# A three-layer dynamic-filter stack: TensorE's order in convolution tiles, and VectorE's wait for the residual sum in the third layer

## The chip, the cores and the metric

The kernel runs on one core of one Trainium2 chip. The metric is the device time of one execution in microseconds (us), the median of several runs. The engines are TensorE (PE in the rows, PEld its weight loads), VectorE (DVE), ScalarE (ACT), GpSimd (POOL) and SyncE (SP), which issues the DMAs here.

## The reference, cut to what matters

The input is 16 images of 64 channels and 192 x 192 pixels in fp32. Three dynamic-filter layers (DDF) run one after the other on each image; each multiplies nine shifted copies of its input by a channel filter `cf` (one number per channel and tap) and a spatial filter `sf` (one number per pixel and tap), and adds the nine products:

```python
out = 0
for t in range(9):
    u, v = t // 3, t % 3
    out = out + xp[:, :, u:u+H, v:v+W] * cf[:, :, t, None, None] * sf[:, t:t+1, :, :]
```

`sf` is a 1x1 convolution of the layer's input to nine taps, with the mean over the taps taken off and divided by their standard deviation. `cf` comes from the mean of the layer's input over all pixels, through a small two-layer network. Layer 1 (L0) goes on with a leaky ReLU, a 3x3 convolution from 64 to 64 channels, a bias and the residual `x + out`. Layers 2 and 3 (L1) are two such DDF layers with a ReLU between them, and again a residual: `y + out`, where y is what layer 1 gave.

## The kernel before

The upper and the lower half of an image stand on partitions 0 to 63 and 64 to 127, so all 128 partitions work. Each half is cut into 24 tiles of 4 rows (768 pixels a partition). A loop over the images has a body of 72 tiles, three layers of 24; `ddf` is 0, 1 or 2 for layers 1, 2 and 3, and `i` is the tile.

Work on a tile goes through nine positions (`pos`), one for each tap. At each, TensorE spreads the tap's spatial filter from rows to all channels of its half (L1027, two matmuls) into one of two PSUM buffers, `spread`, and VectorE multiplies the shifted image by the channel filter and the spread filter (L907, the product). TensorE's spread of position p waits until the product of position p - 2 has freed the buffer (L1016). GpSimd adds products to a tile's sum in `prod` (L497). In layer 1 and in the first three tiles of layer 2 (`alone` tiles) it makes six additions, and VectorE adds two more taps itself (L819). In the other tiles GpSimd makes five additions, and TensorE adds the rest in PSUM (`acc`): two more products at positions 1 to 4 of the next tile, and GpSimd's finished sum at positions 5 and 6 (L1003), for which it waits (L1047). In layer 3 the residual y is added too: `kept` holds y's tile, of which TensorE adds one half at position 4 (L1044) and GpSimd the other, as a sixth, half-size addition (L478).

The products of a tile lie in slots of `prod`. Before VectorE writes a slot, `freed` (L253) says how many of GpSimd's additions must be done; the additions are counted in `sum_step`. For each slot it looks in the list `taken` of the slots that the tile before gave to GpSimd. A product that goes to no slot (tap 0, which starts a sum, tap 8, which starts `acc` in PSUM, and taps 1 and 3 of an `alone` tile) has the slot None, and in the list of a layer-3 tile the residual also stands as None, in the last place.

The spatial filters of tile n + 2 and n + 3 are prepared during tile n, as a chain of small steps over the engines: on TensorE `filt` (L977, the 1x1 convolution), `variance` (L983), `take_high` (L987) and `take_middle` (L992), with ScalarE's squares, logarithms and rounding and VectorE's `normalise` (L735) between them, and DMAs that place the result.

The 3x3 convolution of layer 1 runs as 24 groups, one in each tile from the fourth of layer 1 to the third of layer 2 (the convolution tiles). A group is nine pieces of matmuls (L1076): six blocks, which contract over 128 partitions, and three "half rows", which contract over 64 and are called quarters in the change's words. A table, `by_tap` (L1100), says after which position's spread which pieces are issued. The first piece waits until VectorE has stored the group before (L844, issued after the product of position 0), and the last gives VectorE the next one to store.

The order of all this is written out by hand: each engine runs its own loop, in program order, and semaphores hold it where it must wait.

Of the kernel before, what the change touches and what calls it, by code (L numbers as in the profile page):

```python
# [95 lines left out]
def ddf_stack_kernel(nc, x, wspatial_in, bspatial_in, w1_in, b1_in, w2_in, tabs_in, wconv_in, bconv_in,  # L96
# [3 lines left out]
    with ctx:  # L100
# [130 lines left out]
        def alone(ddf, i):  # L231

            return ddf == 0 or (ddf == 1 and i < EARLY)
# [5 lines left out]
        def adds(ddf, i):  # L239

            return ADDED[0] if alone(ddf, i) else ADDED[ddf]
# [10 lines left out]
        def freed(im, ddf, i, slot):  # L252

            last = (ddf, i - 1) if i else ((ddf - 1) % DDFS, TILES - 1)
            taken = [None if tap == RESIDUAL else (SLOTS_0 if alone(*last) else SLOTS)[tap] for tap in adds(*last)]
            return added(im, ddf, i) - len(taken) + taken.index(slot) + 1 if slot in taken else None

        def convolved(im, t):

# [697 lines left out]
        def _(pe):  # L957
# [124 lines left out]
            def image_body(im, more, first_only=False):  # L1082
# [14 lines left out]
                        mm.then_inc(conv_ready, 1)  # L1097

                whole = [(odd, v) for odd in range(2) for v in range(3)] + [("half rows", v) for v in range(3)]
                by_tap = {2: whole[0:2], 3: whole[2:3], 4: whole[3:5], 5: whole[5:6], 6: whole[6:7], 7: whole[7:9]}  # L1100

                def step(im, ddf, i, par, last_of=None):
                    n = im * PER_IMAGE + ddf * TILES + i
                    second, third = ahead(ddf, i, 2, more), ahead(ddf, i, 3, more)
                    for pos, tap in enumerate(order(ddf, i)):
                        hidden_of = None
                        if ddf == 2 and more and (i, tap) == (CF_STEP, CF_TAP):
                            hidden_of = (im + 1) * DDFS
                        if (ddf, i) == SPLIT and tap == 1:
                            hidden_of = im * DDFS + 1  # L1110
                        spread_filter(im, ddf, i, par, pos, tap, im * DDFS + ddf if i == 0 and ddf != 1 else None,
                                      hidden_of)
                        if pos == 0 and second:
                            variance(n + 2)
                        if last_of is not None:
                            accumulate(last_of, 2, TILES - 1, 1, pos)
                        if ddf and i > 0 and not alone(ddf, i - 1):
                            accumulate(im, ddf, i - 1, 1 - par, pos)
                        if pos == 5 and second:
                            take_high(n + 2)  # L1120
                        if pos == 7 and second:
                            take_middle(n + 2)
                        if pos == 7 and third:
                            to_ddf, to = third
                            if to_ddf == 1:
                                pe.wait_ge(conv_stored, convolved(im, place(1, to)))
                            if ddf == 1 and to_ddf == 2:
                                pe.wait_ge(tile_done, finished(im, 1) + (to - START) % TILES + 1)
                            if ddf == 2 and to_ddf == 0:
                                pe.wait_ge(x_summed, (im + 1) * PIECES + to // 2 + 1)  # L1130
                            filt(n + 3, to_ddf, to)
                        if pos in by_tap and (ddf == 0 and i >= 3 or ddf == 1 and i < EARLY):
                            group((ddf * TILES + i - 2) % GROUPS, by_tap[pos])
# [108 lines left out]
```

## Time and profile before

| | us |
|---|---|
| median of 3 runs | 14316.27 |
| lowest, highest | 14305.85, 14319.36 |
| the profiled execution | 14327.62 |
| its span, first to last instruction | 14325.8 |

The page of the profiled execution gives the engines' busy time and its share of the span: PE 12095.1 (84%), DVE 12013.8 (84%), POOL 11820.6 (83%), ACT 4510.4 (31%). The mean granted clock of TensorE is 0.893 of full speed. So three engines are about equally busy over the whole, and which one sets the pace has to be read layer by layer. An image takes about 891 us of the span; the page's shares are means over its three layers. In a timeline a merged row (x3, x5) stands for that many instructions of one kind in a row, with the time from the first start to the last end; the bracket at its end is the idle time of the engine before it and what ended it.

### The profile page before, as it was taken

What the parts mean: (1) busy time and instruction counts of PE and PEld (TensorE: products, weight loads), DVE (VectorE), ACT (ScalarE), POOL (GpSimd) and SP (SyncE); (2) the same over time, 40 slices, a digit from 0 to 9 for tenths busy, and PEclk for the clock granted to TensorE, in tenths of its full rate; (3) what the DMA queues carried; (4) which work ended last, traced back from release to release, by engine and by line L of the source; (5) the groups of instructions that cost most, each with busy time, mean ns of one, the idle gap of its engine ahead of it and who ended that gap; (6) DMA issues with size and microseconds to landing.
All of it is one profiled execution on the core that took longest, in us unless ns stands there. A gap on an engine that the chain in (4) does not pass through costs nothing.

```text
span 14325.8 us, 242631 instructions
## 1 busy us (share of the span) xinstructions
PE 12095.1 (84%) x63291; PEld 4306.3 (30%) x63291; DVE 12013.8 (84%) x14542; ACT 4510.4 (31%) x12561; POOL 11820.6 (83%) x6584
## 2 busy tenths in 40 slices
PE   6888888888888888888888888888888888888888
PEld 2322323223232332323323233232332323323233
DVE  7879788797887978879788797887978879788897
ACT  2333323333233332333323333233332333323332
POOL 6878888788887887878888788787888878878887
PEclk9989989898898988989889898898988989889898
DMA  3232422323223242232422324223242232423322
GB/s 68 70 90 52 103 51 73 86 53 101 53 74 85 53 102 50 74 85 55 102 49 76 83 55 101 49 77 81 55 103 49 79 79 55 103 48 82 77 58 75
DMA packets 1188989, 1044.36 MB, mean 73 GB/s; under 512 B 345026, under 2 KB 1088834, under 8 KB 1187522
## 3 DMA queue, kind: packets, MB, share of 16 engines
q1 hardware_dynamic: 1187522, 1027.43, 28.2%
q8 instruction: 599, 9.81, 0.3%
q14 instruction: 868, 7.11, 0.2%
HBM read 401.05 MB, written 471.86 MB: 61 GB/s over the span
## 4 chain that ended last, share of the span: by engine, by line
issue 49%; PE 24%; POOL 16%; DVE 8%; POOLq 2%; DVEq 1%; ACT 0%; SPq 0%; DMA 0%; ACTq 0%
POOL prod L497 13%; PE acc L1076 9%; PE acc L1003 7%; PE spread L1027 5%; DVE prod L907 3%; POOL prod L478 3%; DVE img_a L844 2%; POOLq L492 1%; DVE spread L907 1%; PE p_chain L977 1%; DVE acc L907 1%; DVE prod L819 1%; PE p_norm L992 0%; PE p_norm L987 0%; DVEq L894 0%
## 5 line engine op out<-in xcount | busy, mean ns | idle before, releaser
L497 POOL TENSOR_TENSOR prod<-prod 128x768 f32<-128x768 f32 x6192 | 11438.0, 1850 | 2464.6 <-DVE prod L907 960.9
L907 DVE SCALAR_TENSOR_TENSOR prod<-img_a,cf,spread 128x768 f32<-128x768 f32 x5600 | 5457.7, 1009 | 564.1 <-PE spread L1027 510.5
L1027 PE MATMUL spread<-filters,wcopy 54*128 54x384 bf16 x20736 | 3634.3, 354 | 1695.9 <-DVE prod L907 1299.5
L1003 PE MATMUL acc<-prod,ident 128*128 128x384 f32 x8640 | 4381.8, 593 | 68.1 <-POOL prod L497 34.6
L907 DVE SCALAR_TENSOR_TENSOR prod<-img_b,cf,spread 128x768 f32<-128x768 f32 x3072 | 3025.3, 1011 | 1331.3 <-PE spread L1027 662.8
L1076 PE MATMUL acc<-img_b,wconv 128*64 128x384 f32 (+1 forms) x19200 | 3067.7, 524 | 326.0 <-DVE img_a L844 319.3
L1027 PEld LDWEIGHTS spread<-filters,wcopy 54*128 54x128 bf16 x20736 | 980.0, 94 | 6685.8 <-DVE prod L907 3725.0
L1003 PEld LDWEIGHTS acc<-prod,ident 128*128 128x128 f32 x8640 | 1419.1, 206 | 936.0 <-issue 799.2
L537 ACT ACTIVATE parts<-p_norm 128x192 bf16<-128x192 f32 x1152 | 380.1, 330 | 3377.5 <-PE p_norm L987 3377.1
L532 ACT ACTIVATE parts<-p_norm 128x192 bf16<-128x192 f32 x1152 | 380.4, 330 | 3226.0 <-DVE p_norm L735 3217.0
L1076 PEld LDWEIGHTS acc<-img_b,wconv 128*64 128x64 f32 (+1 forms) x19200 | 924.6, 142 | 1290.7 <-issue 1229.3
L907 DVE SCALAR_TENSOR_TENSOR spread<-img_a,cf,spread 128x768 f32<-128x768 f32 x864 | 878.1, 1016 | 84.3 <-PE spread L1027 76.9
L520 ACT ACTIVATE rstd<-p_chain,masks 128x192 f32<-128x192 f32 x1152 | 482.2, 419 | 1426.5 <-PE p_chain L983 1426.5
L819 DVE TENSOR_TENSOR prod<-prod,spread 128x768 f32<-128x768 f32 x832 | 793.2, 953 | 28.6
L983 PE MATMUL p_chain<-squares,wvar 128*128 128x192 f32 x2304 | 725.0, 398 | 76.1 <-ACT squares L513 75.8
L524 ACT ACTIVATE rstd<-rstd,masks 128x192 f32<-128x192 f32 x1152 | 523.9, 455 | 37.7
L735 DVE SCALAR_TENSOR_TENSOR p_norm<-p_chain,bcol,rstd 128x192 f32<-128x192 f32 x1152 | 484.0, 420 | 45.4 <-issue 44.4
L513 ACT ACTIVATE squares<-p_chain,bcol 128x192 f32<-128x192 f32 x1152 | 484.3, 420 | 52.1 <-PE p_chain L977 51.5
L983 PEld LDWEIGHTS p_chain<-squares,wvar 128*128 128x128 f32 x2304 | 363.1, 198 | 343.2 <-ACT squares L513 192.9
L844 DVE SCALAR_TENSOR_TENSOR img_a<-acc,bconv,img_a 128x384 f32<-128x384 f32 (+1 forms) x800 | 440.5, 595 | 0.0
L522 ACT ACTIVATE rstd<-rstd 128x192 f32<-128x192 f32 x1152 | 418.6, 363 | 36.5
L977 PE MATMUL p_chain<-img_a,wfilt 128*32 128x192 f32 x6144 | 426.6, 351 | 4.1 <-ACT img_a L547 4.1
(94 smaller groups left out, 5858.5 us busy)
## 6 DMA issues: line engine op xcount, KB each, us to landing
parts_dram<-parts SPq DMA_DIRECT2D x1152, 144.0 KB, 1.8
img_b<-result SPq DMA_DIRECT2D x1536, 96.0 KB, 2.2
y_dram<-img_a SPq DMA_DIRECT2D x384, 384.0 KB, 2.6
kept<-y_dram SPq DMA_DIRECT2D x384, 384.0 KB, 3.3
result_dram<-result SPq DMA_DIRECT2D x768, 192.0 KB, 2.7
img_a<-in_x SPq DMA_DIRECT2D x330, 384.0 KB, 5.5
filters<-parts_dram SPq DMA_DIRECT2D x2304, 40.5 KB
img_a<-in_x SPq DMA_DIRECT2D x30, 432.0 KB, 5.4
```

What stands on the lines that cost most here:

```text
L497: nc.gpsimd.tensor_tensor(out=total, in0=total, in1=prod[:, (SLOTS_0 if own else SLOTS)[tap], :], op=ALU.add).then_inc(sum_step, 1)
L513: nc.scalar.activation(squares[:], p_filt, ACT.Square, bias=bcol[:, ddf:ddf + 1]).then_inc(squares_ready, 1)
L524: nc.scalar.activation(rstd[:], rstd[:], ACT.Ln, bias=masks[:, 2:3]).then_inc(inv_step, 1)
L735: nc.vector.scalar_tensor_tensor(out=normed, in0=p_filt, scalar=bcol[:, ddf:ddf + 1], in1=rstd[:], op0=ALU.add, op1=ALU.mult).then_inc(nor ...
L819: nc.vector.tensor_tensor(out=flat(dst), in0=flat(prod[:, slot, :]), in1=psum_rows(spread[buf]), op=ALU.add).then_inc(pair_ready, 1)
L844: op = nc.vector.scalar_tensor_tensor(out=y, in0=part, scalar=bconv[:, 0:1], in1=y, op0=ALU.add, op1=ALU.add)
L907: nc.vector.scalar_tensor_tensor(out=dst, in0=patch, scalar=cf[:, min(ddf, 1), tap:tap + 1], in1=psum_rows(spread[buf]), op0=ALU.mult, op1 ...
L977: mm = nc.tensor.matmul(flat(p_chain[q, 0:W]), lhsT=wfilt[:, ddf, :], rhs=rows(source[ddf], place(ddf, i) * ROWS + row + 1, 1, 1), start=T ...
L983: nc.tensor.matmul(p_var, lhsT=wvar[:], rhs=squares[:], start=True, stop=True).then_inc(var_ready, 1)
L1003: return nc.tensor.matmul(psum_rows(acc, 2 * chunk, 2), lhsT=ident[:], rhs=flat(prod[:, slot, chunk * CHUNK:(chunk + 1) * CHUNK]), start=F ...
L1027: mm = nc.tensor.matmul(psum_rows(spread[(par + pos) % 2], 2 * chunk, 2), lhsT=wcopy[c, tap, :], rhs=flat(filters[c, par, :]), start=True, ...
L1076: mm = nc.tensor.matmul(psum_rows(acc[m], 2 * odd + j, count), lhsT=weights, rhs=rows(img_b[rows_in], at, count, v), start=(kind != "half ...
```

## The change

`freed` no longer looks up the slot None, so a product that goes to no slot gets no count and waits for none of GpSimd's additions. The table `by_tap` issues three blocks after position 2, one after 3, two after 4, none after 5, and all three half-row pieces after 6 (before: 2, 1, 2, 1, 1, and 2 after position 7). In `alone` tiles `variance` moves from position 0 to position 1 and `filt` from position 7 to position 8.

```diff
-            return added(im, ddf, i) - len(taken) + taken.index(slot) + 1 if slot in taken else None
+            return added(im, ddf, i) - len(taken) + taken.index(slot) + 1 if slot is not None and slot in taken else None
...
-                by_tap = {2: whole[0:2], 3: whole[2:3], 4: whole[3:5], 5: whole[5:6], 6: whole[6:7], 7: whole[7:9]}
+                by_tap = {2: whole[0:3], 3: whole[3:4], 4: whole[4:6], 6: whole[6:9]}
...
-                        if pos == 0 and second:
+                        if pos == (1 if alone(ddf, i) else 0) and second:
                             variance(n + 2)
...
-                        if pos == 7 and third:
+                        if pos == (8 if alone(ddf, i) else 7) and third:
```

VectorE at the joint of the first two tiles of layer 3, before: the last product of the first tile (into `acc`) and the first two of the second. L882 is the wait for GpSimd's additions, L894 the wait for the spread.

```order
L907 SCALAR_TENSOR_TENSOR acc<-img_b,cf,spread 128x4x192
L882 ISA
L894 ISA
L907 SCALAR_TENSOR_TENSOR prod<-img_b,cf,spread 128x768
L882 ISA
L894 ISA
L907 SCALAR_TENSOR_TENSOR prod<-img_b,cf,spread 128x768
```

The same place after:

```order
L907 SCALAR_TENSOR_TENSOR acc<-img_b,cf,spread 128x4x192
L894 ISA
L907 SCALAR_TENSOR_TENSOR prod<-img_b,cf,spread 128x768
L882 ISA
L894 ISA
L907 SCALAR_TENSOR_TENSOR prod<-img_b,cf,spread 128x768
```

The tile's first product has lost its wait for GpSimd; the second keeps its own, for the first addition of the tile before.

TensorE in a convolution tile of layer 1 before, from the spread of position 2 to that of position 4; L1089 and L1091 are the waits for VectorE's store and for the input rows.

```order
L1027 MATMUL spread<-filters,wcopy 128x2x192 x2
L1089 ISA
L1091 ISA x2
L1076 MATMUL acc<-img_b,wconv 64x2x192 x4
L1016 ISA
L1018 ISA
L1027 MATMUL spread<-filters,wcopy 128x2x192 x2
L1076 MATMUL acc<-img_b,wconv 64x2x192 x2
L1016 ISA
L1027 MATMUL spread<-filters,wcopy 128x2x192 x2
```

The same place after:

```order
L1027 MATMUL spread<-filters,wcopy 128x2x192 x2
L1089 ISA
L1091 ISA x2
L1076 MATMUL acc<-img_b,wconv 64x2x192 x6
L1016 ISA
L1018 ISA
L1027 MATMUL spread<-filters,wcopy 128x2x192 x2
L1076 MATMUL acc<-img_b,wconv 64x2x192 x2
L1016 ISA
L1027 MATMUL spread<-filters,wcopy 128x2x192 x2
```

Three blocks (x6) instead of two stand between the spreads of positions 2 and 3.

TensorE at the end of a convolution tile before, from the spread of position 6 to that of position 8:

```order
L1027 MATMUL spread<-filters,wcopy 128x2x192 x2
L1076 MATMUL acc<-img_b,wconv 64x2x192 x4
L1016 ISA
L1027 MATMUL spread<-filters,wcopy 128x2x192 x2
L991 ISA
L992 MATMUL p_norm<-parts,minus 128x192
L974 ISA
L977 MATMUL p_chain<-img_a,wfilt 32x192 x4
L1076 MATMUL acc<-img_b,wconv 64x2x192 x8
L1016 ISA
L1027 MATMUL spread<-filters,wcopy 128x2x192 x2
```

And after, from the spread of position 6 to `filt`:

```order
L1027 MATMUL spread<-filters,wcopy 128x2x192 x2
L1076 MATMUL acc<-img_b,wconv 64x2x192 x12
L1016 ISA
L1027 MATMUL spread<-filters,wcopy 128x2x192 x2
L991 ISA
L992 MATMUL p_norm<-parts,minus 128x192
L1016 ISA
L1027 MATMUL spread<-filters,wcopy 128x2x192 x2
L974 ISA
L977 MATMUL p_chain<-img_a,wfilt 32x192 x4
```

All three half-row pieces now stand before the spread of position 7, and between the spreads of positions 7 and 8 only `take_middle` is left; `filt` follows the spread of position 8. The orders of ScalarE, GpSimd and SyncE are the same in both kernels.

## Rows read from the trace of the kernel before

**Rows 1.** the page, costliest groups: count, busy us, mean ns, idle before it and its releaser
```profile
L497 POOL TENSOR_TENSOR prod<-prod 128x768 f32<-128x768 f32 x6192 | 11438.0, 1850 | 2464.6 <-DVE prod L907 960.9
```

**Rows 2.** busy time by stretch: layer 1, layer 2, layer 3
```profile
core 0: us, PE busy (x) PEld busy (x) DVE busy (x) ACT busy (x) POOL busy (x), PEclk, DMA share, GB/s
4560.00:4700.00 140.00, 116.55 (x761) 37.09 (x763) 130.63 (x163) 34.60 (x121) 118.57 (x63) 0.89 0.20 46
4900.00:5090.00 190.00, 178.95 (x833) 65.42 (x831) 180.12 (x206) 74.43 (x201) 183.57 (x103) 0.96 0.22 67
5130.00:5400.00 270.00, 232.34 (x954) 87.46 (x952) 197.59 (x224) 95.45 (x221) 214.12 (x129) 0.88 0.46 113
```

**Rows 3.** timeline of GpSimd, start of layer 3: start, us, what, idle before
```profile
5111.86 9.37 POOL L497 TENSOR_TENSOR prod<-prod 128x768 f32<-128x768 f32 x5 [8.03 <-DVE prod L907]
...
5124.47 9.37 POOL L497 TENSOR_TENSOR prod<-prod 128x768 f32<-128x768 f32 x5 [2.17 <-DVE prod L907]
```

**Rows 4.** timeline of GpSimd, end of layer 3
```profile
5403.99 9.36 POOL L497 TENSOR_TENSOR prod<-prod 128x768 f32<-128x768 f32 x5 [2.18 <-DVE prod L907]
5413.43 0.99 POOL L478 TENSOR_TENSOR prod<-prod,kept 128x384 f32<-128x384 f32 x1
```

**Rows 5.** timeline of VectorE, start of layer 3
```profile
5109.85 2.86 DVE L907 SCALAR_TENSOR_TENSOR prod<-img_b,cf,spread 128x768 f32<-128x768 f32 x3 [0.27 <-DVE cf L799]
...
5122.46 2.86 DVE L907 SCALAR_TENSOR_TENSOR prod<-img_b,cf,spread 128x768 f32<-128x768 f32 x3 [3.51 <-POOL prod L478]
```

**Rows 6.** timeline of GpSimd, inside layer 2
```profile
5034.73 46.66 POOL L497 TENSOR_TENSOR prod<-prod 128x768 f32<-128x768 f32 x25
```

**Rows 7.** timeline of TensorE, one tile of layer 2, spread to spread
```profile
5070.03 0.34 PE L1027 MATMUL spread<-filters,wcopy 54*128 54x384 bf16 x2 [0.20 <-DVE prod L907]
...
5079.38 0.34 PE L1027 MATMUL spread<-filters,wcopy 54*128 54x384 bf16 x2 [0.20 <-DVE prod L907]
```

**Rows 8.** timeline of TensorE, layer 3, the residual's matmuls
```profile
5266.60 0.81 PE L1044 MATMUL acc<-kept,ident 128*128 128x384 f32 x2
5267.34 0.34 PE L1027 MATMUL spread<-filters,wcopy 54*128 54x384 bf16 x2
```

**Rows 9.** timeline of TensorE, layer 2, add of a finished sum
```profile
5085.24 0.91 PE L1003 MATMUL acc<-prod,ident 128*128 128x384 f32 x2
```

**Rows 10.** timeline of VectorE, layer 2, last product of that tile
```profile
5088.59 1.02 DVE L907 SCALAR_TENSOR_TENSOR acc<-img_a,cf,spread 128x768 f32<-128x768 f32 x1
```

**Rows 11.** timeline of VectorE, end of layer 3 and next image
```profile
5413.73 1.02 DVE L907 SCALAR_TENSOR_TENSOR acc<-img_b,cf,spread 128x768 f32<-128x768 f32 x1
...
5417.46 1.01 DVE L907 SCALAR_TENSOR_TENSOR prod<-img_a,cf,spread 128x768 f32<-128x768 f32 x1
```

**Rows 12.** timeline of VectorE, convolution tiles of layer 1
```profile
4666.02 1.14 DVE L844 SCALAR_TENSOR_TENSOR img_a<-acc,bconv,img_a 128x384 f32<-128x384 f32 x2
...
4677.39 1.94 DVE L907 SCALAR_TENSOR_TENSOR prod<-img_a,cf,spread 128x768 f32<-128x768 f32 x2 [0.56 <-PE spread L1027]
4679.24 1.14 DVE L844 SCALAR_TENSOR_TENSOR img_a<-acc,bconv,img_a 128x384 f32<-128x384 f32 x2
...
4706.41 1.14 DVE L844 SCALAR_TENSOR_TENSOR img_a<-acc,bconv,img_a 128x384 f32<-128x384 f32 x2
...
4711.10 1.02 DVE L907 SCALAR_TENSOR_TENSOR spread<-img_a,cf,spread 128x768 f32<-128x768 f32 x1 [0.37 <-PE spread L1027]
...
4718.57 1.94 DVE L907 SCALAR_TENSOR_TENSOR prod<-img_a,cf,spread 128x768 f32<-128x768 f32 x2 [0.89 <-PE spread L1027]
4720.43 1.14 DVE L844 SCALAR_TENSOR_TENSOR img_a<-acc,bconv,img_a 128x384 f32<-128x384 f32 x2
```

**Rows 13.** timeline of TensorE, convolution tiles of layer 1
```profile
4667.43 1.51 PE L1076 MATMUL acc<-img_b,wconv 128*64 128x384 f32 x8 [0.92 <-DVE img_a L844]
...
4707.81 2.83 PE L1076 MATMUL acc<-img_b,wconv 128*64 128x384 f32 x8 [0.92 <-DVE img_a L844]
...
4716.74 1.52 PE L1076 MATMUL acc<-img_b,wconv 64*64 64x384 f32 x16
```

## The prediction

> **What bounds the kernel now.** The page gives three engines 83 to 84% of the span, so it names no bound. I went first to the costliest groups [rows 1]: GpSimd's additions (L497) fill 11438 us, with 2464.6 us of idle time in front of them, most of it ended by VectorE's products. The busiest idler is the place to ask where that time lies, so next came the busy time of one stretch in each layer [rows 2]. The reader is to divide each engine's busy time by the stretch. Layer 2 keeps all three engines at 94 to 97%. In layer 1 VectorE is busy 93% (130.63 of 140), GpSimd 85%. In layer 3 VectorE has 73%, GpSimd 79%, TensorE 86%: nobody is full, so there a wait sets the pace, not an engine.
>
> The timelines of layer 3 show that wait. GpSimd starts a tile's five additions at 5111.86 and the next tile's at 5124.47, 12.61 us later; its own work is 10.43 (5403.99 to 5413.43 + 0.99) [rows 3, 4]. Before each tile it is idle 2.17 to 2.18 us until VectorE's product. VectorE for its part stands still (3.51 us) until GpSimd's L478, the residual's addition, ends, and then starts the tile with tap 0 [rows 5]. So each waits for the other in turn: GpSimd ends, VectorE makes two products, GpSimd starts. The program says why: tap 0 has the slot None, and `freed` finds None as the place of the residual in the list of the tile before, so tap 0 waits for all six additions, though its buffer in `prod` is another.
>
> In layer 1's convolution tiles the chain runs on VectorE. Four tiles take 4720.43 - 4666.02 = 54.41, or 13.60 each; a short one 13.22, with 0.56 idle before position 8, a long one 14.02, with 0.37 idle before position 3 and 0.89 before position 8, all ended by TensorE's spread [rows 12]. In the short one the two blocks after position 2 took 1.51, in the long one 2.83, which is TensorE at 2.4 and at 1.2 GHz; both times it had been idle 0.92 just before, waiting for VectorE's store [rows 13].
>
> **The change part by part.** First the wait in layer 3. Without it VectorE goes straight on from tap 8 of one tile to tap 0 of the next; its next wait, tap 1's, is for the first of the earlier tile's additions only. GpSimd can then run on without a pause. Layer 2 shows what that looks like: 25 additions in 46.66 us, 1.87 each, back to back across tiles, beside a VectorE 95% busy [rows 2, 6]. In layer 3 a tile of GpSimd is 10.43 and a gap of 0.08 such as stands between its last addition and L478 [rows 4], so 10.51. The 23 steps from the first tile's additions to the last's take 5403.99 - 5111.86 = 292.13 in this image, 12.70 each [rows 3, 4]. Saved: 23 x (12.70 - 10.51) = 50.4 us an image, 806 us in 16.
>
> What could be late next? TensorE stops at position 5 for GpSimd's finished sum and holds the following spreads back; by then VectorE has the products of positions 0 to 5, so GpSimd has work for its next five additions and the stop costs nothing. TensorE's and VectorE's own loop must be shorter than 10.51: in layer 2 it is 9.35 a tile [rows 7], small waits included, and layer 3 adds the half of the residual, 0.74 from its start to the next spread [rows 8]; 10.09 in all. That leaves 0.4 us, the least cover in this sum. The queue of SyncE keeps its order, and the DMA engines' 0.46 share grows by 12.7/10.5 to 0.56.
>
> Second, the joint to the next image. Today VectorE's last product of layer 3 starts at 5413.73 and the first of the next image at 5417.46, 3.73 later [rows 11], which is 3.04 after GpSimd's end (5414.42). Where GpSimd sets the pace, VectorE is ahead: in layer 2 the last product of a tile starts 3.35 after TensorE takes up the earlier tile's sum (5085.24 to 5088.59) [rows 9, 10]. So the next image would start 3.35 + 3.73 = 7.08 after the end of GpSimd's last tile but one, 10.51 - 7.08 = 3.4 before the end of its last. Gain 3.4 + 3.0 = 6.4 at 15 joints, 97 us. Both ends are 0 (the new image starts no earlier against GpSimd's end) and 97; I take 97, since layer 1 waits for VectorE and not for GpSimd. The two taps of the first tile that also lose a wait are inside this sum.
>
> Third, TensorE's order in the 384 convolution tiles (24 an image). At the tile's end the three half-row pieces, 1.5 x 1.52 = 2.28 [rows 13], stand between the spreads of positions 6 and 7 and have for cover VectorE's product, its leaky ReLU and another product, about 2.8; with two spreads of 0.3 they overrun it by some 0.2. Position 8's spread then has nothing before it. So 0.56 or 0.89 goes and 0.2 comes: a short tile is 13.22 - 0.56 + 0.2 = 12.86. In front, three blocks replace two before position 3. At 2.4 GHz the third costs 0.76: the spread of position 3 would be done at 4667.43 + 1.51 + 0.76 + 0.34 = 4670.04 in the short tile, and VectorE, which has its store, two products, a sum and `normalise` to do first, 1.14 + about 3.1 from 4666.02, comes to it at 4670.2. Nothing is late. At 1.2 GHz it costs up to 1.42 on top of the 0.37 already late: 14.02 - 0.89 + 0.2 + 1.42 = 14.75; if the clock is back for the third block, 0.76 and 14.09. Short tiles become shorter, long ones longer. If all were short, 384 x (12.86 - 13.60) = -284 us; if all were long at 14.75, +442. No row shows the new mix. Half and half gives 13.48 with the lower long tile and 13.80 with the upper, on both sides of 13.60, the row it is nearest to; I take 0.
>
> The Trainium skill (TensorE: Matmul & The Clock Gate, "What's actually happening") says of this clock that "the default state is throttled, and activity releases the throttle". Rows 13 agree as far as they go: the slow blocks follow pauses. By that rule alone the collecting of pieces speaks against the change, since the stretch from position 7 to the store has less work in it than before; it is the rival of long tiles below.
>
> Fourth, `variance` one position later and `filt` one later. The chain has a tile to spare on DMAs, and VectorE's `normalise` comes after position 2, some 4 us behind `variance`; ScalarE's four steps between take under 2 us. Cost 0; if that cover fails, the step's delay of about 1 us a tile would show before L735, up to 16 x 27 = 432 us, on the side of the long tiles.
>
> Sum against the profiled execution: 14327.6 - 806 - 97 + 0 = 13424.6. The median of the runs is 11.4 lower, so the forecast is 13413 us.
>
> **Rivals.** *GpSimd slows* when VectorE no longer pauses. In layer 1 an addition is busy 118.57/63 = 1.88, in layer 2 183.57/103 = 1.78 [rows 2]. At the former, a tile of layer 3 is 0.5 longer: +184, 13597. Against it: layer 2's VectorE is as busy as any. The Trainium skill (SBUF — State Buffer, "Who interferes with whom") says a VectorE instruction contends with GpSimd when it has two SBUF inputs; layer 3's products read one and PSUM, layer 1's leaky ReLU reads two. By it the 1.88 stays in layer 1 and nothing is added.
>
> *TensorE becomes the bound of layer 3.* It is busy 232.34 in 270 us at a granted clock of 0.88 [rows 2], 10.93 a tile of 12.70; with 0.4 of waits a tile would be 11.3: +0.8 x 368 = 294, 13707. Against it: much of this ran at 1.2 GHz after the very stalls that go, and in layer 2 the clock is 0.96.
>
> *Long convolution tiles.* All at 14.09: +0.49 x 384 = 188, 13601. *Short ones*: -284, 13129.
>
> *The wait is not what holds.* If TensorE's stop for the same sum held VectorE as long as L882 does, only the convolution tiles would change: 14316. Against it: GpSimd's idle time ends with tap 1, five positions ahead of that stop.
>
> *Slower than before.* The one mechanism that could do it is the clock: TensorE at 1.2 GHz through all convolution tiles. Its busy time there is 0.83 x 13.60 = 11.3 a tile at clock 0.89 [rows 2]; at 0.5 that is 20.1, and the tile with it: +6.5 x 384 = 2496, 15909. It decides from 13.60 + 903/384 = 15.95 a tile. Against it: the half-row pieces and blocks after position 3 run at 2.4 GHz even in the long tile shown.
>
> **How the numbers follow.** Forecast 65%, long convolution tiles 10%, short ones 8%, slower GpSimd 5%, TensorE's bound 7%, no effect of the wait 3%, slower 2%. The forecast's own range is 13320 to 13500: 0 to -97 of the joint, 10.51 give or take 0.1, the mixed convolution tile give or take 0.15. With the long tiles and the slower GpSimd it is 13290 to 13610; left out are the short tiles, TensorE's bound, no effect and slower, 20%. A change under 0.2% (29 us) can't be told from none. Faster by more than that: all but the last two, and a little of those, 95%; within 2%; slower 3%.
>
> **What would show it.** Layer 3 of the new profile: no wait of L907 for L478, GpSimd 97% busy or more, a tile of 10.5 and a granted clock above 0.93; if instead a tile is 11.3 and TensorE is full, the second rival was right. Layer 1: no idle time before position 8, 0.2 before position 7, and before position 3 either none or about 1.1 us, by the clock; `normalise` (L735) without a wait. The first product of an image before the end of GpSimd's last addition. The prediction is wrong if layer 3 still has GpSimd idle before its first addition, or if the convolution tile's mean leaves 13.2 to 14.1.

## The result, and the profile after

The changed kernel takes 13688.65 us (median of 4 runs, 13675.05 to 13697.89) against 14315.18 for the one before in the same comparison (14305.85 to 14319.36): a ratio of 0.9562, 95% interval 0.9546 to 0.9579. The forecast was 13413, its range 13290 to 13610. So the kernel became faster, by 626.5 us instead of 903. The profiled execution took 13675.05 us, with a span of 13673.3.

First the busy time of one stretch in each layer, as in [rows 2] and with the same columns; the layer-3 stretch holds tiles in which GpSimd has no pause.

```profile
4365.00:4505.00 140.00, 119.28 (x742) 41.49 (x742) 126.44 (x158) 34.88 (x120) 115.96 (x61) 0.83 0.19 46
4716.00:4906.00 190.00, 179.06 (x834) 65.19 (x826) 179.25 (x205) 73.81 (x199) 183.64 (x102) 0.96 0.22 68
4950.00:5110.00 160.00, 150.15 (x694) 57.75 (x692) 139.63 (x158) 69.81 (x159) 154.04 (x93) 1.00 0.62 155
```

Layer 2 is as before. In layer 3 TensorE's clock went from 0.88 to 1.00 and GpSimd from 79% to 96%: somebody is full now. In layer 1 it went the other way. VectorE's share fell from 93% to 90%, TensorE's busy time rose, and the clock fell from 0.89 to 0.83. The starts of the first products of the layers, as means over the images, say the same in us per image: layer 1 328.9 to 339.6, layer 2 254.2 to 255.7, layer 3 306.9 to 253.8. That is 40.9 less an image, 654 in 16, beside 652.6 between the two profiled executions.

The page's rows that answer to [rows 1], and VectorE's leaky ReLU:

```profile
L497 POOL TENSOR_TENSOR prod<-prod 128x768 f32<-128x768 f32 x6192 | 11448.8, 1852 | 1817.8 <-DVE prod L819 1028.4
L830 DVE SCALAR_TENSOR_TENSOR result<-prod 128x768 f32<-128x768 f32 x384 | 443.0, 1154 | 0.0
```

GpSimd's addition is as long as before (1852 ns), and 647 us of its idle time are gone; the leaky ReLU is longer (1154 ns, before 1010). What ended most of GpSimd's remaining idle time is now the sum of layer 1 (L819), no longer the product of layer 3.

**Layer 3.** GpSimd's timeline near the layer's end, tiles 19 to 23, answers to [rows 3, 4]:

```profile
5127.98 9.39 POOL L497 TENSOR_TENSOR prod<-prod 128x768 f32<-128x768 f32 x5
5137.44 1.00 POOL L478 TENSOR_TENSOR prod<-prod,kept 128x384 f32<-128x384 f32 x1
5138.40 9.36 POOL L497 TENSOR_TENSOR prod<-prod 128x768 f32<-128x768 f32 x5
...
5148.79 9.38 POOL L497 TENSOR_TENSOR prod<-prod 128x768 f32<-128x768 f32 x5
...
5161.06 9.40 POOL L497 TENSOR_TENSOR prod<-prod 128x768 f32<-128x768 f32 x5 [1.80 <-DVE prod L907]
...
5180.95 1.00 POOL L478 TENSOR_TENSOR prod<-prod,kept 128x384 f32<-128x384 f32 x1
```

No bracket stands before 5138.40 and 5148.79: the tiles follow each other without a pause, 10.42 and 10.39 apart. One pause of 1.80 is left before 5161.06, and the last addition ends at 5181.95. VectorE in the same place (answering to [rows 5, 11]):

```profile
5129.38 2.13 DVE L907 SCALAR_TENSOR_TENSOR prod<-img_b,cf,spread 128x768 f32<-128x768 f32 x2 [0.85 <-PE spread L1027]
...
5134.27 1.23 DVE L759 TENSOR_SCALAR weighted<-w,edges 128x13 f32<-128x13 f32 x1
...
5138.59 1.75 DVE L771 SCALAR_TENSOR_TENSOR terms<-hidden,w 128x117 f32<-128x117 f32 x1
...
5142.30 1.71 DVE L783 SCALAR_TENSOR_TENSOR cf_sq<-cf_raw 128x9 f32<-128x9 f32 x1
...
5177.68 1.01 DVE L907 SCALAR_TENSOR_TENSOR acc<-img_b,cf,spread 128x768 f32<-128x768 f32 x1
5181.17 0.22 DVE L853 MEMSET img_b<- 64x192 f32 x1 [2.47 <-issue]
5181.45 1.01 DVE L907 SCALAR_TENSOR_TENSOR prod<-img_a,cf,spread 128x768 f32<-128x768 f32 x1
```

The wait for L478 is gone. But the next image's channel filter is worked out here in tiny steps, and three of them last 1.2 to 1.75 us. The kernel before does the same lines once more between layers 2 and 3, while GpSimd stands idle:

```profile
5107.56 0.28 DVE L771 SCALAR_TENSOR_TENSOR terms<-hidden,w 128x117 f32<-128x117 f32 x1
...
5108.19 0.17 DVE L783 SCALAR_TENSOR_TENSOR cf_sq<-cf_raw 128x9 f32<-128x9 f32 x1
```

Each long one ends with one of GpSimd's additions, of 1.87 or 1.88 each: L759 at 5135.50, the fourth addition of its tile at 5127.98 + 4 x 1.88 = 5135.50; L771 at 5140.34, the first of the next at 5140.27; L783 at 5144.01, the third at 5144.02. They stand until the running addition is done. The Trainium skill (SBUF — State Buffer, "Who interferes with whom") says that a VectorE instruction with two SBUF inputs contends with a GpSimd instruction that reads SBUF; L771 (0.28 against 1.75) agrees. So do two steps of the same kind that read PSUM and SBUF or one tensor of SBUF only, L765 and L778: started beside an addition, they take 0.16 and 0.26, as long as elsewhere (0.17 and 0.28). The new image starts at 5181.45, 0.5 before GpSimd's end, where 3.4 was predicted.

The stalls alone do not make the pause: kernels 3, 5 and 8 below have the same steps in the same places, and GpSimd's pauses in layer 3 come to 0 to 0.5 us an image there, against 2.0 in the change. What differs is the tile after the stalls, the one that starts at 5145.79. TensorE there, and the windows view of that tile (columns of [rows 2]):

```profile
5145.00 0.34 PE L1027 MATMUL spread<-filters,wcopy 54*128 54x384 bf16 x2 [2.23 <-DVE prod L907]
...
5146.36 1.65 PE L1003 MATMUL acc<-prod,ident 128*128 128x384 f32 x2
```

```profile
5145.79:5159.06 13.27, 12.52 (x45) 4.39 (x44) 9.88 (x15) 4.01 (x10) 12.72 (x9) 0.74 0.19 52
```

TensorE rested 2.23 us for the product behind L783, then ran at 1.2 GHz (1.65 where 0.91 is usual, [rows 9]), and its spreads came late. The tile takes 13.27 us at a granted clock of 0.74; in kernel 5 it takes 11.46 at 0.85, and GpSimd has no pause.

**Convolution tiles.** TensorE in two tiles of layer 1, answering to [rows 13]:

```profile
4429.67 3.47 PE L1076 MATMUL acc<-img_b,wconv 128*64 128x384 f32 x12 [0.92 <-DVE img_a L844]
...
4436.71 2.17 PE L1076 MATMUL acc<-img_b,wconv 64*64 64x384 f32 x24
...
4443.38 4.11 PE L1076 MATMUL acc<-img_b,wconv 128*64 128x384 f32 x12 [0.93 <-DVE img_a L844]
...
4447.85 1.55 PE L1076 MATMUL acc<-img_b,wconv 128*64 128x384 f32 x4
```

VectorE in the same tiles, answering to [rows 12]; each tile begins with L844:

```profile
4428.27 1.14 DVE L844 SCALAR_TENSOR_TENSOR img_a<-acc,bconv,img_a 128x384 f32<-128x384 f32 x2
...
4433.46 1.02 DVE L907 SCALAR_TENSOR_TENSOR spread<-img_a,cf,spread 128x768 f32<-128x768 f32 x1 [0.87 <-PE spread L1027]
...
4441.97 1.14 DVE L844 SCALAR_TENSOR_TENSOR img_a<-acc,bconv,img_a 128x384 f32<-128x384 f32 x2
...
4447.96 1.02 DVE L907 SCALAR_TENSOR_TENSOR spread<-img_a,cf,spread 128x768 f32<-128x768 f32 x1 [1.67 <-PE spread L1027]
...
4451.45 1.01 DVE L907 SCALAR_TENSOR_TENSOR prod<-img_a,cf,spread 128x768 f32<-128x768 f32 x1 [0.55 <-PE spread L1027]
4452.38 2.20 DVE L830 SCALAR_TENSOR_TENSOR result<-prod 128x768 f32<-128x768 f32 x1
...
4458.22 1.13 DVE L844 SCALAR_TENSOR_TENSOR img_a<-acc,bconv,img_a 128x384 f32<-128x384 f32 x2
```

Two blocks took 1.51 at 2.4 GHz and 2.83 at 1.2 [rows 13], so three would take about 2.3 and 4.2. They take 3.47 and 4.11: mostly and wholly at 1.2. In the second tile the fourth block is slow too (1.55). The spread of position 3 is late by 0.87 and 1.67, and in the second tile position 5's by 0.55 as well. Then the leaky ReLU (L830), now behind its usual time, meets a running addition and takes 2.20. Tiles of 13.70 and 16.25. The idle time before position 8 of [rows 12] is gone, as the change meant, but the tile is not shorter: over all images the mean from tile to tile is 14.17, before 13.67. This mean is of two kinds. In tiles 4 to 22 of all images, 46 of 304 take 16.25 in the mean, and in each of these the leaky ReLU takes over 1.2 us; the other 258 take 13.80, and in none of them does it.

### The profile page after: what moved, and what is told of

It is laid out like the page before. It is cut to its first block, busy times and chain, and to the rows that moved or that the text cites. A ratio compares the mean times of both kernels' runs of the same rounds, so it can differ in the third digit from the quotient of the medians.

```text
span 13673.3 us, 241887 instructions
## 1 busy us (share of the span) xinstructions
PE 11884.9 (87%) x63291; PEld 4371.1 (32%) x63291; DVE 12053.7 (88%) x14542; ACT 4534.9 (33%) x12561; POOL 11817.2 (86%) x6584
## 4 chain that ended last, share of the span: by engine, by line
issue 61%; POOL 20%; PE 13%; DVE 4%; POOLq 2%; ACT 0%; DVEq 0%; SPq 0%; ACTq 0%
POOL prod L497 19%; PE acc L1003 7%; PE spread L1027 3%; DVE prod L907 2%; POOLq L492 2%; PE acc L1076 1%; DVE acc L907 1%; PE p_chain L977 1%; PE acc L1044 0%; POOL prod L478 0%; PE p_chain L983 0%; DVE img_a L844 0%; PE p_norm L992 0%; DVE spread L907 0%; POOLq L494 0%
## 5 line engine op out<-in xcount | busy, mean ns | idle before, releaser
L497 POOL TENSOR_TENSOR prod<-prod 128x768 f32<-128x768 f32 x6192 | 11448.8, 1852 | 1817.8 <-DVE prod L819 1028.4
L1003 PE MATMUL acc<-prod,ident 128*128 128x384 f32 x8640 | 4057.8, 554 | 194.9 <-POOL prod L478 115.2
L1076 PE MATMUL acc<-img_b,wconv 128*64 128x384 f32 (+1 forms) x19200 | 3164.1, 550 | 323.4 <-DVE img_a L844 308.8
L1003 PEld LDWEIGHTS acc<-prod,ident 128*128 128x128 f32 x8640 | 1328.5, 193 | 1015.1 <-issue 682.8
L1076 PEld LDWEIGHTS acc<-img_b,wconv 128*64 128x64 f32 (+1 forms) x19200 | 1096.8, 153 | 1583.9 <-issue 1557.7
L537 ACT ACTIVATE parts<-p_norm 128x192 bf16<-128x192 f32 x1152 | 381.5, 331 | 3559.3 <-PE p_norm L987 3558.7
L532 ACT ACTIVATE parts<-p_norm 128x192 bf16<-128x192 f32 x1152 | 381.5, 331 | 2084.7 <-DVE p_norm L735 2084.7
L819 DVE TENSOR_TENSOR prod<-prod,spread 128x768 f32<-128x768 f32 x832 | 793.2, 953 | 28.6
L542 ACT ACTIVATE parts<-p_norm 128x192 bf16<-128x192 f32 x1152 | 373.2, 324 | 217.6 <-PE p_norm L992 217.6
L830 DVE SCALAR_TENSOR_TENSOR result<-prod 128x768 f32<-128x768 f32 x384 | 443.0, 1154 | 0.0
L844 DVE SCALAR_TENSOR_TENSOR img_a<-acc,bconv,img_a 128x384 f32<-128x384 f32 (+1 forms) x800 | 440.2, 594 | 0.0
```

The costliest lines, as they stand in the source:

```text
L497: nc.gpsimd.tensor_tensor(out=total, in0=total, in1=prod[:, (SLOTS_0 if own else SLOTS)[tap], :], op=ALU.add).then_inc(sum_step, 1)
L819: nc.vector.tensor_tensor(out=flat(dst), in0=flat(prod[:, slot, :]), in1=psum_rows(spread[buf]), op=ALU.add).then_inc(pair_ready, 1)
L830: nc.vector.scalar_tensor_tensor(out=result[:, par, :], in0=prod[:, par, :], scalar=SLOPE, in1=prod[:, par, :], op0=ALU.mult, op1=ALU.max, ...
L1003: return nc.tensor.matmul(psum_rows(acc, 2 * chunk, 2), lhsT=ident[:], rhs=flat(prod[:, slot, chunk * CHUNK:(chunk + 1) * CHUNK]), start=F ...
L1076: mm = nc.tensor.matmul(psum_rows(acc[m], 2 * odd + j, count), lhsT=weights, rhs=rows(img_b[rows_in], at, count, v), start=(kind != "half ...
```

## The experiments

The convolution tile is the mean from one tile's first product to the next one's, over tiles 4 to 22 of layer 1 in all images; "3 late" is the share of tiles in which VectorE waits for position 3's spread, with the mean wait; "8" is the mean wait for position 8's. Each kernel's ratio is to the kernel before, on the same chip; kernels 1 to 4 ran on one chip, 5 and 6 on another, 7 to 9 on a third, and the kernel before took 14310 to 14332 on them, so a difference of some 20 us between rows of different chips says nothing.

| kernel | median us | ratio, 95% interval | tile us | 3 late | 8 | clock of the profiled run |
|---|---|---|---|---|---|---|
| before | 14315 | | 13.67 | 58%, 0.18 | 0.75 | 0.893 |
| the change | 13688.65 | 0.9562, 0.9546–0.9579 | 14.17 | 96%, 1.07 | 0 | 0.905 |
| 1 wait alone | 13492.05 | 0.9428, 0.9413–0.9444 | 13.67 | 57%, 0.18 | 0.75 | 0.927 |
| 2 order alone | 14552.95 | 1.0164, 1.0147–1.0181 | 14.31 | 98%, 1.14 | 0 | 0.870 |
| 3 two blocks | 13524.48 | 0.9451, 0.9435–0.9467 | 13.72 | 65%, 0.19 | 0 | 0.913 |
| 4 old table | 13491.65 | 0.9425, 0.9409–0.9440 | 13.62 | 90%, 0.34 | 0.44 | 0.910 |
| 5 `variance` x3 | 13188.50 | 0.9202, 0.9187–0.9217 | 12.74 | under 1%, 0 | 0 | 0.952 |
| 6 old table, x3 | 13189.11 | 0.9202, 0.9187–0.9218 | 12.77 | 0%, 0 | 0.11 | 0.949 |
| 7 as 5, steps spread | 13138.84 | 0.9171, 0.9156–0.9186 | 12.74 | 1%, 0 | 0 | 0.955 |
| 8 `variance` once, late | 13522.10 | 0.9439, 0.9424–0.9455 | 13.71 | 100%, 0.86 | 0 | 0.903 |
| 9 before, x3 | 14217.55 | 0.9922, 0.9905–0.9938 | 13.24 | 2%, 0.01 | 0.57 | 0.915 |

**1 and 2: the two halves of the change.** The kernel before with the new `freed` alone, and the change with the old one.

```diff
-            return added(im, ddf, i) - len(taken) + taken.index(slot) + 1 if slot in taken else None
+            return added(im, ddf, i) - len(taken) + taken.index(slot) + 1 if slot is not None and slot in taken else None
```

> The wait of tap 0 and tap 8 in layer 3 is gone, TensorE's order is that of before. Theory A (the longer convolution tiles come from TensorE's new order, and are independent of the wait): layer 3 as in the changed kernel (253.7 us an image from first product to the next image's first, against 307.6), layer 1 as before (329.5 against 340.8), layer 2 as before; 53.5 to 55 us an image less than before, 13440 to 13475 us. Theory B (layer 1 is longer because VectorE and GpSimd come into it shifted by the missing wait): layer 1 at 340, about 13650 us.

> TensorE's new order alone, with the wait of before. Theory A: layer 1 longer by 11 us an image and layer 2 by 1.5, 14315 + 16 x 12.5 = 14515, give or take 30; idle time before position 3 about 1.1 us in every convolution tile, none before position 8. Theory B: layer 1 no longer than before, 14250 to 14330 us.

The wait alone gives 818 us (14310.31 before, on that chip) and ends 17 to 52 us above what was expected; the order alone costs 243, and its time lies 8 above the range that was expected. On top of the wait the order costs 13688.65 - 13492.05 = 197. So the two halves work against each other, and they do not quite add up: the order costs 46 less beside the new wait, with tiles of 14.17 instead of 14.31. In the 15 tiles from tile 5 on of the sixth image, the windows view (columns of [rows 2]) shows the wait alone and then the order alone:

```profile
4329.20:4534.14 204.94, 172.61 (x1170) 55.56 (x1170) 189.79 (x241) 51.71 (x181) 172.71 (x92) 0.93 0.20 47
```

```profile
4668.84:4884.24 215.40, 184.48 (x1170) 64.36 (x1170) 194.12 (x241) 52.21 (x180) 172.26 (x91) 0.86 0.19 45
```

The same 1170 matmuls take 172.61 us in one order and 184.48 in the other. The order adds no work; the granted clock is 0.93 with one and 0.86 with the other.

**3 and 4: which part of the order.** The change with two blocks after position 2, and with the old table (the chain's steps still moved).

```diff
-                by_tap = {2: whole[0:3], 3: whole[3:4], 4: whole[4:6], 6: whole[6:9]}
+                by_tap = {2: whole[0:2], 3: whole[2:3], 4: whole[3:5], 5: whole[5:6], 6: whole[6:9]}
```

```diff
-                by_tap = {2: whole[0:3], 3: whole[3:4], 4: whole[4:6], 6: whole[6:9]}
+                by_tap = {2: whole[0:2], 3: whole[2:3], 4: whole[3:5], 5: whole[5:6], 6: whole[6:7], 7: whole[7:9]}
```

> The changed kernel with two blocks after position 2, one after 3, two after 4, one after 5 (as before) and all three half-row pieces after 6; variance and filt moved as in the change. Theory A1 (the third block in front of position 3's spread is what costs): idle before position 3 falls from 1.13 to 0.4 or less, none before position 8, a tile of 13.0 instead of 14.15; 384 x 1.1 = 420 us less than the changed kernel, 13250 to 13330 us. Theory A2 (the half-row pieces at position 6 and the moved chain steps leave TensorE quiet from position 7 on, and it is the clock at 1.2 GHz in every tile that costs): the two blocks take 2.8 us in every tile, leaky collides with GpSimd as often as now, 13400 to 13550 us.

> The changed kernel with the table of before (2, 1, 2, 1, 1 pieces and two half-row pieces after position 7); only variance and filt moved, and the wait gone. Theory A1: idle before position 3 as before (0.17 on the mean), before position 8 0.75 less filt's 0.46, so 0.3; a tile of 13.2, 384 x 0.9 = 350 us less than the changed kernel, 13300 to 13400 us. Theory A2 in the form that the moved chain steps are to blame: position 3 idle in all tiles, 13500 us or more.

In this order the place of the blocks carries the price: with two after position 2, 164 of the 197 us are back. The chain's steps cost nothing, and gain nothing: 13491.65 against the 13492.05 of the wait alone. Both kernels were expected to be faster than that, since each takes away idle time before position 8 (0.75 to 0 and to 0.44). The tile did not get shorter: the time comes back at other places. With two blocks VectorE waits 0.56 in the mean before position 7; with the old table 90% of the tiles have a late position 3, up from 57%. Theory A1 missed both. Kernel 3's time lies in the range of A2, of whose signs two came in part: its two blocks take 2.8 in 69% of the tiles, and 61 of its leaky ReLUs take over 1.2 us, as many as in the change. There is a pattern besides: orders that wait at quite different places came out at 13.62 to 13.72 a tile.

**5, 6 and 8: is it the clock?** If the half-clock blocks are what holds the tile, TensorE must not rest so much ahead of them. In the convolution tiles `variance` (two passes, 0.59) was issued at positions 0, 1 and 2, each time with the same operands and the same result, of which only the last signals: 2 x 0.59, about 1.2 us of added TensorE work a tile, in gaps. Nothing of the work is left out. Kernel 5 has the change's table, 6 the old one. Kernel 8 is the control: `variance` once, at the last of these places.

```diff
-            def variance(m):
+            def variance(m, last=True):
...
-                nc.tensor.matmul(p_var, lhsT=wvar[:], rhs=squares[:], start=True, stop=True).then_inc(var_ready, 1)
+                mm = nc.tensor.matmul(p_var, lhsT=wvar[:], rhs=squares[:], start=True, stop=True)
+                if last:
+                    mm.then_inc(var_ready, 1)
...
-                        if pos == (1 if alone(ddf, i) else 0) and second:
-                            variance(n + 2)
+                        grouped = ddf == 0 and i >= 3 or ddf == 1 and i < EARLY
+                        at = 2 if grouped else 1 if alone(ddf, i) else 0
+                        if pos <= at and second and (grouped or pos == at):
+                            variance(n + 2, last=pos == at)
```

```diff
-                        if pos == (1 if alone(ddf, i) else 0) and second:
+                        if pos == (2 if ddf == 0 and i >= 3 or ddf == 1 and i < EARLY else 1 if alone(ddf, i) else 0) and second:
```

> The changed kernel, with variance's matmul issued three times in each convolution tile (after the spreads of positions 0, 1 and 2; the same result each time, ScalarE is told of the last), so that TensorE has work in its pauses before the first blocks. Nothing of the work is left out. Theory C (it is TensorE's clock that holds the convolution tile: in its pauses it falls to 1.2 GHz, the blocks after position 2 run slow, and an order that saves time elsewhere only brings more slow tiles): the three blocks take about 2.2 us in nearly all tiles, idle before position 3 falls from 1.13 to 0.2 or less, a tile 12.7 to 12.9 instead of 14.15; 384 x 1.3 = 500 us less than the changed kernel, 13100 to 13280 us. Theory D (TensorE's queue of work in front of position 3 is simply too long, whatever the clock): 1.0 us more work a tile in that queue, no gain, 13690 to 14000 us.

> The same repetition of variance in the kernel with the table of before and variance and filt moved (e4_old_table, 13492). Theory C: the two blocks after position 2 take 1.5 in nearly all tiles, no idle before position 3, 0.45 before position 8, a tile of 13.0 to 13.1 instead of 13.65; 13492 - 384 x 0.6 = 13260, between 13220 and 13330 us, slower than e5_repeat by the idle before position 8. Theory D: 13490 to 13800 us.

> The changed kernel with variance issued once, after the spread of position 2 in convolution tiles: the control for the repetition. Theory C (clock): TensorE is as quiet or quieter before the blocks, the three blocks take 3.5 to 4.1 us, idle before position 3 1.1 us or more, 13650 to 13800 us. Theory G (the later place of variance, not the added work, gave e5_repeat its time): 13190 to 13250 us.

Kernel 5 takes 500 us off the change, inside what was expected; kernel 6, with the old table, comes to the same time within 1 us, 31 below its range. TensorE in kernel 5 (its added lines move the later ones by two: L1078 is L1076 of the others):

```profile
4429.70 0.59 PE L983 MATMUL p_chain<-squares,wvar 128*128 128x192 f32 x2
...
4430.63 0.59 PE L983 MATMUL p_chain<-squares,wvar 128*128 128x192 f32 x2
4431.63 2.15 PE L1078 MATMUL acc<-img_b,wconv 128*64 128x384 f32 x12 [0.41 <-DVE img_a L844]
```

The rest before the blocks is 0.41 instead of 0.92, and the three blocks take 2.15 instead of 3.47 to 4.11. The windows of the 15 tiles, the change first, then kernel 5:

```profile
4399.74:4614.69 214.95, 184.25 (x1170) 64.35 (x1170) 194.14 (x241) 52.30 (x180) 172.37 (x91) 0.86 0.19 45
```

```profile
4238.30:4429.30 191.00, 174.76 (x1231) 65.96 (x1230) 188.87 (x242) 52.60 (x180) 172.50 (x91) 1.00 0.22 50
```

More matmuls (1231) in less busy time (174.76), at clock 1.00; VectorE is busy 188.87 of 191.00, so it is the bound and the table no longer counts: kernel 6 has VectorE busy 188.84 of 191.31. The control does not have this: kernel 8's position 3 is late in every tile, its clock in the 15 tiles 0.88:

```profile
4343.90:4548.93 205.03, 181.07 (x1170) 63.77 (x1170) 190.40 (x241) 52.66 (x180) 172.45 (x91) 0.88 0.20 47
```

TensorE in kernel 8 ahead of the blocks:

```profile
4398.88 0.34 PE L1027 MATMUL spread<-filters,wcopy 54*128 54x384 bf16 x2 [0.59 <-DVE prod L907]
4399.80 0.34 PE L1027 MATMUL spread<-filters,wcopy 54*128 54x384 bf16 x2 [0.59 <-DVE prod L907]
4400.07 0.87 PE L983 MATMUL p_chain<-squares,wvar 128*128 128x192 f32 x2
4401.07 3.42 PE L1076 MATMUL acc<-img_b,wconv 128*64 128x384 f32 x12
```

Right ahead of the blocks it rests 0.13 here, 0.17 in the mean, less than kernel 5, and the blocks take 3.42 even so; `variance` in front of them is slow already (0.87 instead of 0.59). So it is not the last rest that decides. What kernel 8 lacks against kernel 5 is the work in the two pauses of 0.59 before.

Kernel 8's time lies between the ranges of its two theories. So of the 500 us the place of `variance` gives 166 (13688.65 to 13522.10) and the repetition 334. The tile of 13.7 returns here in a fifth kernel, and with three blocks after position 2: their price depends on what TensorE does before them. The Trainium skill (TensorE: Matmul & The Clock Gate, "What's actually happening") has it that "the default state is throttled, and activity releases the throttle"; kernels 8 and 5 agree, 0.88 and 1.00 with the same work but for the repetition.

**7: the steps that meet GpSimd.** As kernel 5, with the small channel-filter steps at the end of layer 3 spread over four tiles instead of two.

```diff
-                                if (i, tap) == (CF_STEP, 4):
+                                if (i, tap) == (CF_STEP + 1, 4):
                                     channel_terms(im + 1, 0)
...
-                                if (i, tap) == (CF_STEP, 6):
+                                if (i, tap) == (CF_STEP + 2, 6):
                                     channel_variance(im + 1, 0)
-                                if (i, tap) == (CF_STEP + 1, 5):
+                                if (i, tap) == (CF_STEP + 3, 5):
                                     channel_deviation(im + 1, 0)
```

> e5_repeat (13188) with VectorE's small channel-filter steps for the next image spread over tiles 20 to 23 of layer 3 instead of 20 and 21. Theory E (a small VectorE step with two SBUF inputs stands still until GpSimd's running addition ends, 1.0 to 1.5 us each; packed in two tiles these stalls outrun VectorE's lead, spread over four they stay inside the 1.5 us of idle time that each tile has): tiles 20 and 21, now 13.4 and 11.5 us, come down to about 11 each and GpSimd has no idle time there; 15 x 3 to 4 us = 45 to 60 us less, 13125 to 13150 us. Theory F (the two tiles are long because TensorE waits for the hidden layer's matmul and loses its clock there): no change, 13180 to 13195 us, with the idle before tile 21's products as now.

Kernel 7 ends 49.7 us below kernel 5, in the range of theory E. VectorE and then GpSimd in kernel 7:

```profile
4941.34 0.77 DVE L771 SCALAR_TENSOR_TENSOR terms<-hidden,w 128x117 f32<-128x117 f32 x1
...
4954.73 1.40 DVE L783 SCALAR_TENSOR_TENSOR cf_sq<-cf_raw 128x9 f32<-128x9 f32 x1
...
4966.76 1.68 DVE L799 SCALAR_TENSOR_TENSOR cf<-cf_raw,cf_inv,tabs 128x9 f32<-128x9 f32 x1
4968.36 1.01 DVE L907 SCALAR_TENSOR_TENSOR acc<-img_b,cf,spread 128x768 f32<-128x768 f32 x1
4970.18 0.22 DVE L853 MEMSET img_b<- 64x192 f32 x1 [0.81 <-DVE acc L907]
4970.46 1.01 DVE L907 SCALAR_TENSOR_TENSOR prod<-img_a,cf,spread 128x768 f32<-128x768 f32 x1
```

```profile
4972.26 1.00 POOL L478 TENSOR_TENSOR prod<-prod,kept 128x384 f32<-128x384 f32 x1
```

The steps still stand behind additions, but the next image starts 2.8 before GpSimd's end (4973.26), against 0.5 in the change and in kernel 5. Only part of this is theory E's. Over the images VectorE's last product starts 4.9 before GpSimd's end, against 4.25 in kernel 5, which is 0.65 more lead. The rest lies behind that product: from it to the new image pass 2.06 in the mean instead of 3.55. VectorE's idle time before L853, 2.47 in the change, is 0.81 here, where L799 stands behind an addition (1.68) right ahead of the last product. What that idle time is was not tested. Nor do the runs rule out theory F for the tile after the stalls: its clock rises too, from 0.85 to 1.00, and it goes from 11.46 to 9.9. At 13138.84 this is the fastest version, 550 us below the change.

**9: the repetition in the kernel before.** `variance` itself is changed as in kernel 5.

```diff
-                        if pos == 0 and second:
-                            variance(n + 2)
+                        grouped = ddf == 0 and i >= 3 or ddf == 1 and i < EARLY
+                        at = 2 if grouped else 0
+                        if pos <= at and second:
+                            variance(n + 2, last=pos == at)
```

> The kernel before, wait and order unchanged but for variance issued three times in convolution tiles (after positions 0, 1, 2, the last one told to ScalarE). Theory C: no half-speed blocks, so no idle before position 3, and 0.1 to 0.5 before position 8; a tile of 12.8 to 13.1 instead of 13.65; 14310 - 384 x 0.55 to 0.85 = 13985 to 14100 us; layer 3 stays at 12.6 a tile. Theory H (the repetition helps only together with the new order): 14250 to 14400 us.

A miss: 108 us faster, less than theory C expected and more than theory H. The clock of the 15 tiles is 1.00 and position 3 is on time, but one wait stays in every tile:

```profile
4607.48 1.94 DVE L907 SCALAR_TENSOR_TENSOR prod<-img_a,cf,spread 128x768 f32<-128x768 f32 x2 [0.56 <-PE spread L1029]
```

It is the wait before position 8, behind `take_middle`, `filt` and two half-row pieces. Kernel 6 has the same table, with `filt` behind position 8, and waits 0.11 there. So at full clock the move of `filt` is worth about 0.46 a tile (tiles of 13.24 and 12.77), the table nothing. Where the clock falls it is the other way round: the moves gave nothing (kernels 1 and 4), and the new table cost 197 (kernel 4 and the change).

## Why the prediction was right about the wait and wrong about the convolution tiles

*The wait in layer 3*: right. GpSimd runs on with almost no pause, at 10.4 a tile (predicted 10.51); TensorE's and VectorE's own loop proved shorter than that, 9.78 in the layer's first tiles (predicted 10.09), with the clock at 1.00. One row was misread on the way, without effect on the sum: of the 2464.6 us of GpSimd's idle time in [rows 1] the products ended 960.9, 39% and not most; the sums of layer 1 (L819) ended nearly as much, 918.3. Neither GpSimd's slowing (1852 ns against 1850) nor TensorE as the bound came.

*What is late next, and the joint*: the joint was over-sized. Term and joint were to give 903; the wait alone gave 818 in the medians and 853 between the profiled executions. In their traces, over all images, the 23 steps from the first tile's additions to the last's fall from 291.6 to 242.2 us, which is 789 in 16 images (predicted 806, the pause included), and the new image starts 0.7 before GpSimd's end instead of 2.6 after it, which is 3.3 x 15 = 49 (predicted 97). The sum let VectorE arrive at the end of the layer with its whole lead: its last product was to start 3.35 after GpSimd's last tile but one, and starts 6.2 after. It took no account of the steps of the next image's channel filter that lie there and stand behind GpSimd's additions; they are a part of this, not all, since with the steps spread (kernel 7) it is still 5.5.

*The convolution tiles*: this is the step that failed. It reads "No row shows the new mix ... I take 0". It took the mix of short and long tiles as given and the order as what is to be priced, and called nothing late with the third block at 2.4 GHz. What it said of the tile's end held: nothing is late at position 8, and 0.06 at position 7 (predicted 0.2). But the clock is an outcome of the order: the blocks after position 2 were slow in 96% of the tiles, against 59% before, and the term is +197 instead of 0. The mean tile, 14.17, is outside of 13.2 to 14.1, which the prediction had set as a sign that it is wrong. The rival with all tiles long named the right cause. Its size is luck: 13601 and the 85 us that the wait alone lacks make 13686, and 13688.65 was measured, but the tiles are not of the 14.09 or 14.75 that were worked out for long ones. The 258 shorter tiles take 13.80, and the 46 long ones 16.25: in these position 3 is 1.7 late instead of 1.0, and the leaky ReLU meets an addition (2.2 instead of 0.95 us), which is no term of the prediction. The rival had a chance of 10%, though the rows of a long tile in the kernel before were known and the change put more work just where that tile was at half clock. Nor do [rows 13] show that the slow blocks follow pauses: the fast ones follow the same pause of 0.92, and kernel 8's slow ones follow hardly any.

*The chain's steps*: 0, as predicted (kernels 1 and 4: 13492.05 and 13491.65).

What stays open: why four orders of unlike waits settle at 13.62 to 13.72 a tile. In the sixth image the 15 tiles take 204.91 us in the kernel before, 204.94 in kernels 1 and 3, 205.07 in kernel 4 and 205.03 in kernel 8, at clocks of 0.93, 0.93, 0.91, 0.88 and 0.88, with TensorE busy for 172.5 to 182.4. So a lower clock need not make the tile longer, and a wait that goes need not make it shorter. The change, too, is at 13.80 but for its 46 long tiles; why about one leaky ReLU in seven meets an addition there, and few do in kernel 8, stays open as well. The traces show the clock of each, not what decides it.

## What to carry to other kernels

Where an engine's clock depends on its load, a stall removed is not a gain until the clock of that stretch has been read again: price a reordering with every tile in its slow form as well, not only with the old mix. Try to hold the clock first, with harmless repeated work in the gaps, and judge the order after that. And where one engine's lead over another is the gain, look for what uses the lead up before the stage ends.

## What the hardware showed that was not expected

About 1.2 us of repeated TensorE work in a tile of 13.7 made the tile 1 us shorter (kernel 8 to 5: 13.71 to 12.74), and TensorE's whole busy time in 15 tiles fell from 181.07 to 174.76. A VectorE instruction on 9 columns took 1.71 us instead of 0.17 while an addition ran on GpSimd, and ended with it, in all 15 images that have the step there. The leaky ReLU, delayed by a late spread, fell into such additions more often: 61 of 384 took over 1.2 us in the change and 15 in the kernel before, so a delay of TensorE could be paid twice.
